# Weight folding, expert transposes and a rounded-halves first norm in a tower kernel on one core

## The edit

- The expert transposes leave the drain of attention; one follows each of 32 main steps of layer 1, and VectorE adds the shared expert while it evicts. For that, layer 1's main pass is written out on TensorE in place of a loop; ScalarE keeps its loop.
- Folding is split: two of the four groups of weights and the vectors go to the drain, what layer 0's input needs stays at the head of the norm, and the other two groups with four of the five sums and one product go between the warm-up steps of layer 0.
- The norm's centring product is two fp32r matmuls: GpSimd rounds a tile into the first half, VectorE subtracts to get the second. GpSimd rounds tile s before it multiplies tile s-9, in one order.

```diff
+        m.cent_r = sb("cent_r", [128, 128], mybir.dt.float32r)
...
-        window_attention(m, buffers)
-        both_layers(m)
+        folding = Folding(m)
+        window_attention(m, buffers, folding)
+        both_layers(m, folding)
...
+            pool.tensor_copy(m.cent_r[:, :], m.const[:, C_CENT64:C_CENT64 + 128])
...
+    FIRST, SECOND = (1, 2), (0, 3)
...
+        self.second_b0 = m.big1[:, 7 * 4 * CHUNKS:7 * 4 * CHUNKS + 128]
+
+    def multiply(self, pe, g, n, bank):
+
+        w, mv, plus = self.jobs[4 * g + n]
+        dst = bank[:, 128 * n:128 * n + 128]
+        if mv is self.ident and not plus:
+            return pe.transpose(dst, w, self.ident)
+        last = pe.matmul(dst, w, mv, start=True, stop=not plus)
+        return pe.matmul(dst, self.ident, mv, start=False, stop=True) if plus else last
+
+    def keep(self, dve, g, bank):
+
+        at = W_FIN0 + 4 * g
+        dve.tensor_copy(self.m.wt[:, at:at + 4, :].rearrange("p n c -> p (n c)"), bank[:, :]).then_inc(self.weights, 1)
+
+    def turn_first(self, pe):
+        m = self.m
+        pe.wait_ge(m.rest_in, m.n_rest)
+        pe.matmul(m.bank[2][:, 0:64], m.rows, self.ident[0:64, 0:64], start=True, stop=True).then_inc(self.small, 1)
+        for g, bank in zip(self.FIRST, m.bank):
+            for n in range(4):
+                last = self.multiply(pe, g, n, bank)
+            last.then_inc(self.turned, 1)
+
+    def keep_first(self, dve):
+        m = self.m
+        dve.wait_ge(self.small, 1)
+        dve.tensor_copy(m.vec[:, :], m.bank[2][:, 0:64]).then_inc(self.small_out, 1)
+        for n, (g, bank) in enumerate(zip(self.FIRST, m.bank)):
+            dve.wait_ge(self.turned, n + 1)
+            self.keep(dve, g, bank)
+
+    def product_first(self, pe, s):
+
+        m = self.m
         if s == 0:
...
-        if 1 <= s <= 2 * groups:
-            g, second = (s - 1) // 2, (s - 1) % 2
...
+            pe.wait_ge(self.weights, 2)
+            product_sums(m, pe, m.bank[2], (D_B0,)).then_inc(self.small, 1)
+        if s == 1:
+            pe.matmul(m.bank[0][:, 0:128], m.wt[:, W_IN, :], m.wt[:, W_B0, :], start=True, stop=True).then_inc(self.small, 1)
+
+    def keep_product(self, dve, s):
+
+        m = self.m
+        if s == 1:
+            dve.wait_ge(self.small, 2)
+            dve.tensor_copy(m.dvec[:, D_B0:D_B0 + 1], m.bank[2][:, D_B0:D_B0 + 1])
+        if s == 2:
+            dve.wait_ge(self.small, 3)
+            for p, slot in enumerate((m.wt[:, W_B0, :], self.second_b0)):
+                half, other = slice(64 * p, 64 * p + 64), slice(64 * (1 - p), 64 * (1 - p) + 64)
+                dve.tensor_copy(slot[half, :], m.bank[0][half, 0:128])
+                last = dve.memset(slot[other, :], 0.0)
+            last.then_inc(self.first_done, 1)
+
+    def beside(self, pe, k, free):
+
+        m = self.m
+        if k == 1:
+            pe.wait_ge(*free)
+        if 1 <= k <= 2:
+            for n in range(2 * k - 2, 2 * k):
+                last = self.multiply(pe, self.SECOND[0], n, m.bank[4])
+            if k == 2:
                 last.then_inc(self.turned, 1)
-        if s == 2 * groups + 2:
-            pe.wait_ge(self.weights, groups)
-            product_sums(m, pe, self.odd, (D_B0, D_C0, D_C1, D_B1, D_OUT)).then_inc(self.small, 1)
-        if s == 2 * groups + 3:
-            for n, w in enumerate((W_B0, W_D0)):
-                last = pe.matmul(self.even[:, 128 * n:128 * n + 128], m.wt[:, W_IN, :], m.wt[:, w, :],
-                                 start=True, stop=True)
-            last.then_inc(self.small, 1)
-
-    def keep(self, dve, s):
...
+        if 3 <= k <= 6:
+            last = self.multiply(pe, self.SECOND[1], k - 3, m.bank[5])
+            if k == 6:
+                last.then_inc(self.turned, 1)
+        if 10 <= k <= 13:
+            if k == 10:
+                pe.wait_ge(self.weights, 4)
+            last = product_sums(m, pe, m.bank[4], ((D_C0, D_C1, D_B1, D_OUT)[k - 10],))
+            if k == 13:
+                last.then_inc(self.small, 1)
+        if k == 14:
+            pe.matmul(m.bank[5][:, 0:128], m.wt[:, W_IN, :], m.wt[:, W_D0, :], start=True, stop=True).then_inc(self.small, 1)
+
+    def keep_second(self, dve):
+        m = self.m
+        for n, g in enumerate(self.SECOND):
+            dve.wait_ge(self.turned, 3 + n)
+            self.keep(dve, g, m.bank[4 + n])
+        dve.wait_ge(self.small, 4)
+        dve.tensor_copy(m.dvec[:, D_C0:D_OUT + 1], m.bank[4][:, D_C0:D_OUT + 1])
+        dve.wait_ge(self.small, 5)
+        dve.tensor_copy(m.wt[:, W_D0, :], m.bank[5][:, 0:128])
+        for slot, scale in ((W_B1, V_LW0), (W_D1, V_LW0), (W_OUT0, V_LW1), (W_OUT1, V_LW1)):
+            last = dve.tensor_scalar(m.wt[:, slot, :], m.wt[:, slot, :], m.vec[:, scale:scale + 1], None, m.ALU.mult)
+        last.then_inc(self.done, 1)
...
+class Experts:
...
+    def __init__(self, m):
+        self.m = m
+        self.turned, self.added = m.sem("experts_turned"), m.sem("experts_added")
+        self.fours = [(l, e) for l in range(LAYERS) for e in range(0, EXPERTS, 4)]
+
+    def turn(self, pe, k):
+
+        m = self.m
+        g, n = (k - 2) // 4, (k - 2) % 4
+        if within(g, len(self.fours)):
+            l, e = self.fours[g]
+            if n == 0:
+                at_least(pe, self.added, g - 1)
+                pe.wait_ge(m.experts_in[l], 32)
+            last = pe.transpose(m.bank[4 + g % 2][:, 128 * n:128 * n + 128], m.experts[:, l, e + n, 0:HID],
+                                m.const[:, C_IDENT:C_IDENT + 128])
+            if n == 3:
+                last.then_inc(self.turned, 1)
+
+    def vector(self, dve):
+        m = self.m
+        for g, (l, e) in enumerate(self.fours):
+            shared = m.vec[:, V_BS0 + l:V_BS0 + l + 1]
+            if e == 0:
+                dve.tensor_scalar(m.experts[:, l, 0:EXPERTS, HID:HID + 1],
+                                  m.vec[:, V_BR + l * EXPERTS:V_BR + (l + 1) * EXPERTS].unsqueeze(2),
+                                  shared, None, m.ALU.add)
+                dve.tensor_copy(m.experts[:, l, EXPERTS, HID:HID + 1], shared)
+                dve.tensor_copy(m.experts[:, l, EXPERTS, 0:HID], m.wt[:, W_S0 + l, :])
             dve.wait_ge(self.turned, g + 1)
+            dve.tensor_tensor(m.experts[:, l, e:e + 4, 0:HID], m.bank[4 + g % 2].rearrange("p (n c) -> p n c", c=128),
+                              m.wt[:, W_S0 + l, :].unsqueeze(1).broadcast_to([128, 4, 128]), m.ALU.add)\
+                .then_inc(self.added, 1)
+
+
+def prepare_route(m, dve):
...
-    dve.wait_ge(route, 6)
-    for l in range(LAYERS):
-        shared = m.vec[:, V_BS0 + l:V_BS0 + l + 1]
-        dve.tensor_scalar(m.experts[:, l, 0:EXPERTS, HID:HID + 1],
-                          m.vec[:, V_BR + l * EXPERTS:V_BR + (l + 1) * EXPERTS].unsqueeze(2),
-                          shared, None, ALU.add)
-        dve.tensor_copy(m.experts[:, l, EXPERTS, HID:HID + 1], shared)
-        dve.tensor_copy(m.experts[:, l, EXPERTS, 0:HID], m.wt[:, W_S0 + l, :])
-        of_layer = m.experts[:, l, 0:EXPERTS, 0:HID]
-        dve.tensor_tensor(of_layer, of_layer, m.wt[:, W_S0 + l, :].unsqueeze(1)
-                          .broadcast_to([128, EXPERTS, 128]), ALU.add)
 
 
...
-            def turn_experts(groups):
...
                     if kind == "drain" and gq == 0:
-                        turn_experts(range(3))
+                        pe.wait_ge(S.shifted, GROUPS_T * TILES)
+                        F.turn_first(pe)
...
-                        for g, (l, e) in enumerate(fours):
-                            dve.wait_ge(S.turned, g + 1)
-                            dve.tensor_copy(m.experts[:, l, e:e + 4, 0:HID],
-                                            m.bank[g % 3].rearrange("p (n c) -> p n c", c=128)).then_inc(S.added, 1)
+                        F.keep_first(dve)
...
-    N, X = FirstNorm(m), FirstMix(m)
+    N, X, E = FirstNorm(m, F), FirstMix(m), Experts(m)
     R0 = Recurrence(m, 0, m.u, m.wide2, N.scaled, lambda c: (c // 4 - WARM_TILE) % TILES + 1)
     R1 = Recurrence(m, 1, m.wide2, m.wide1, X.scaled, lambda c: c // 4 + 1)
+    R0.w_b[1] = F.second_b0
     with m.nc.Block() as block:
         @block.tensor
         def _(pe):
             N.tensor(pe)
-            pe.wait_ge(N.folding.done, 1)
+            pe.wait_ge(F.first_done, 1)
             pe.wait_ge(N.log, N.GROUPS)
             for k in range(WARM):
                 R0.warm_step(pe, k, R0.cleared, R0.summed, R0.stepped)
+                F.beside(pe, k, (N.evicted, TILES))
+            pe.wait_ge(F.done, 1)
             for k in range(COLS):
                 R0.main_step(pe, k)
                 X.between(pe, k)
@@ -1016,7 +1060,9 @@
                 R1.warm_step(pe, k, R1.cleared, R1.summed, R1.stepped)
                 X.beside_next(pe, k, R0)
             X.again_tensor(pe, R0, R1)
-            R1.main_pass(pe, R1.summed, R1.stepped, WARM)
+            for k in range(COLS):
+                R1.main_step(pe, k)
```

(90 more changed lines are left out.)

## The program it belongs to

```python
h = _L0_tok_ref(x, ...)                 # windowed attention, 8x8 windows, 8 heads, 64 features
h = h + _L0_attn_ref(_layernorm(h), ...)   # input product, two tanh recurrences of width 128 with mixing, output product
h = h + _L0_ffn_ref(_layernorm(h), ...)    # 2 layers, one of 16 experts per 64-token row, plus a shared expert

def _layernorm(x, axis=-1, eps=1e-05):
    m = jnp.mean(x, axis=axis, keepdims=True)
    v = jnp.var(x, axis=axis, keepdims=True)
    return (x - m) / jnp.sqrt(v + eps)

# in _L0_attn_ref, for each of two layers l
    bx = x @ B_W[l].T + B_b[l];  dx = x @ D_W[l].T + D_b[l]
    h_t = tanh(h_{t-1} @ A_W[l].T + bx_t)          # 512 steps
    y = hs @ C_W[l].T + C_b[l] + dx
    x = _layernorm(x + y, ln_w[l], ln_b[l])
# in _L0_ffn_ref, for each layer
    h = relu(shared + (h @ Wr[l, route].T + br[l, route]) + h)
```

## Baseline

| stretch of the span (us) | what runs | TensorE busy | VectorE busy | ScalarE busy | GpSimd busy | clock |
|---|---|---|---|---|---|---|
| 235.0 to 246.7 | drain of attention, expert transposes | 7.88 | 8.03 | 4.74 | 0.00 | 1.00 |
| 246.7 to 279.5 | first norm with folding | 31.19 | 16.45 | 14.55 | 10.00 | 0.95 |
| 279.5 to 304.8 | warm-up of layer 0 | 23.92 | 9.63 | 19.38 | 10.55 | 1.00 |
| 480 to 500 | in layer 1's main pass | 19.89 | 0.00 | 12.93 | 0.00 | 1.00 |

### Profiler output for the unedited kernel

One profiled execution on the slowest core, in us unless ns is written; L12 is line 12 of the kernel. 1 busy time (PEld: TensorE's weight loads), 2 busy tenths in 40 slices (PEclk: granted clock), 3 DMA queues, 4 the chain that ended last, 5 costly groups with the idle time before them and its releaser, 6 DMA issues. The chain is left out here.

```text
span 771.0 us, 23143 instructions
## 1 busy us (share of the span) xinstructions
PE 712.3 (92%) x8977; PEld 477.6 (62%) x8977; DVE 460.3 (60%) x748; ACT 446.7 (58%) x857; POOL 264.8 (34%) x284
## 2 busy tenths in 40 slices
PE   5599999999987989999999889997999799899997
PEld 3466666666654569777776878885555233466664
DVE  3589999999997470257758700001788645255555
ACT  2367777777764457443432556664788667444442
POOL 2988888989850252000000000000000077222220
PEclk9899999999999999999999999998999899799999
DMA  3022213331100460022352300000000000011111
GB/s 91 15 82 78 85 42 102 102 100 49 41 17 1 82 135 21 1 58 58 73 89 87 87 12 0 0 0 1 0 1 0 1 0 0 1 42 42 42 42 54
DMA packets 55062, 33.44 MB, mean 43 GB/s; under 512 B 25066, under 2 KB 51288, under 8 KB 55000
## 3 DMA queue, kind: packets, MB, share of 16 engines
q1 hardware_dynamic: 52086, 31.72, 15.9%
q10 hardware_dynamic: 2914, 0.84, 0.5%
HBM read 20.49 MB, written 4.72 MB: 33 GB/s over the span
## 5 line engine op out<-in xcount | busy, mean ns | idle before, releaser
L1557 ACT ACTIVATE big<-bank,dvec 128x128 f32 x256 | 94.0, 368 | 94.7 <-PE bank L1493 86.2
L1499 PE MATMUL bank<-big,wt 128*128 128x128 f32 (+1 forms) x704 | 137.0, 277 | 0.8 <-ACT wt L1119 0.8
L966 POOL CAST halves<-big 128x512 fp32r<-128x512 f32 x16 | 9.8, 611 | 328.7 <-ACT big L955 328.6
L1499 PEld LDWEIGHTS bank<-big,wt 128*128 128x128 f32 x704 | 107.7, 194 | 1.0 <-issue 0.9
L1493 PE MATMUL bank<-big,wt 128*128 128x128 f32 (+1 forms) x504 | 106.7, 294 | 0.4
L1493 PEld LDWEIGHTS bank<-big,wt 128*128 128x128 f32 x504 | 78.9, 192 | 36.1 <-issue 30.8
L770 ACT ACTIVATE big<-bank 128x1024 f32<-128x1024 f32 x64 | 65.6, 1025 | 40.9 <-PE bank L601 40.9
L700 DVE TENSOR_REDUCE big<-bank 128x16 f32<-128x1024 f32 x64 | 77.9, 1218 | 8.9 <-PE bank L588 8.6
L588 PE MATMUL bank<-big 32*64 32x256 f32 x1024 | 71.2, 393 | 11.8 <-POOL big L817 7.4
L703 DVE TENSOR_TENSOR big<-bank,big 128x1024 f32<-128x1024 f32 x64 | 78.3, 1224 | 3.9
L1750 PEld LDWEIGHTS bank<-big 128*128 128x128 f32 x256 | 47.2, 194 | 32.0 <-ACT big L1777 13.7
(11 more groups left out here) (169 smaller groups left out, 1323.5 us busy)
## 6 DMA issues: line engine op xcount, KB each, us to landing
big<-spread_mix SPq DMA_DIRECT2D x16, 512.0 KB, 5.9
big<-big SPq DMA_DIRECT2D x56, 128.0 KB, 2.0
big<-in_x SPq DMA_DIRECT2D x32, 128.0 KB, 2.4
big<-spread_in SPq DMA_DIRECT2D x16, 256.0 KB, 5.8
out<-big SPq DMA_DIRECT2D x32, 128.0 KB, 1.7
experts<-in_L_ffn_Wr SPq DMA_DIRECT2D x4, 512.0 KB, 4.2
const<-in_consts ACTq DMA_DIRECT2D x1, 450.0 KB, 4.3
spread_in<-wt ACTq DMA_DIRECT2D x8, 32.0 KB, 4.2
```

The source lines that it names most:

```text
L1499: pe.matmul(self.bank[g][par], self.w_b[g], x, start=True, stop=False)
L1557: act.activation(self.state_at(k, g), self.bank[g][par], self.m.ACT.Tanh, bias=self.bias).then_inc(ready[g], 1)
```

## Expected

The prediction took TensorE to bound the kernel where the change acts. Its terms, 0 + 4 - 2 + 1 = +3 us, gave 776 us, between 769.5 and 781, with chance 0.52 of slower by over 0.3%.

## On the chip

The edit cost 0.55% of the run time.

The changed kernel takes 779.07 us (776.44 to 782.12) against 775.01 us (772.32 to 778.5) for the kernel before, run alternately with it: a ratio of 1.0055, 95% interval 1.0037 to 1.0072. It is slower by about half a per cent.

| part of the span | before | after | difference |
|---|---|---|---|
| start to the warm-up's first product in layer 0 | 279.9 | 286.8 | +6.9 |
| warm-up of layer 0, to its first main product | 25.3 | 29.9 | +4.6 |
| main pass of layer 0 and warm-up of layer 1 | 150.1 | 150.3 | +0.2 |
| main pass of layer 1, to its count | 75.3 | 70.6 | -4.8 |
| the rest, which the change does not touch | 240.3 | 238.3 | -2.0 |

What follows compares the result with a forecast made beforehand.

Steps and rivals of the forecast that it cites:

- 0 for drain and norm: Drain and norm: starting about 3 us earlier is used up by GpSimd's stops for broadcasts, so 0.
- +4 for the warm-up: Layer 0's warm-up: about 5 us of folding on TensorE, some 0.1 us to spare per 0.96 us step, +4 us.
- -2 for layer 1's main pass: Layer 1's main pass: writing the loop out may give back 0.05 us per step, -2 us; transposes fit the gap.
- +1 for the clock: Norm: a lower clock after TensorE's new idle stretches may cost 1 us.
- The drain ends 3 us earlier: End of attention's drain: without the expert copies on VectorE the norm starts about 3 us earlier.
- A lighter centring product does not shorten the norm: Norm: alone it would finish some 8 us sooner, but GpSimd must multiply tile 0, awaiting the broadcast, before rounding tile 10.
- The stops just use up the 3 us: Norm: GpSimd stops twice, finishes rounding only near 275.5; the last logarithm comes near 280, as before.
- The strongest way to be faster that was named: Layer 1's main pass: written out, steps take 0.96 us instead of 1.12, 10 us less for 64 steps, time 768 us.
- The clock as a bound of its own: Norm, rival theory of the experiments: TensorE at half clock, its 1.2 us product setting about 2.1 us per tile; no chance given.

## Afterwards

### Why the prediction was right in direction, and which terms were mis-sized

The main cause of the loss is the order of work on GpSimd in the first norm. In one instruction stream it rounds tile s and then multiplies tile s-9, and that product waits for a broadcast through DRAM. Rounding of later tiles stands behind the wait, VectorE's subtraction stands behind the rounding, and TensorE's centring product behind both: GpSimd waited 3.81 and 4.75 us for broadcasts, and TensorE stood idle 4.77 and 5.24 us. The norm took 42.9 us where it had taken 33.2. With the products merely 14 tiles behind instead of 9 the last tile's column sums ended 32.2 us after the norm's start instead of 42.3, and the kernel took 774.06 us, level with the kernel before (ratio 0.9994, 0.9972 to 1.0016), where the changed kernel has 1.0055 (1.0037 to 1.0072).

The prediction was slower, 776 us, from a sum of 0 for drain and norm, +4 for the warm-up, -2 for layer 1's main pass and +1 for the clock. Point by point:

- *The drain ends 3 us earlier once the expert copies leave it.* Right: the norm began at 243.9 instead of 246.7 us.
- *A lighter centring product does not shorten the norm, since GpSimd stops twice for broadcasts before it may round on.* Right in mechanism; both stops were there, at the two products named.
- *The stops just use up the 3 us, and the last logarithm stays near 280 us, with 1 us for the clock.* This is the step that was mis-sized most: the warm-up's first product came 6.9 us later than before, where +1 was forecast. The forecast took 1.4 us per tile from VectorE's rows and put the first store at 253.5 us; it went out at 255.47, the second at 260.23, and the broadcasts let GpSimd go on at 263.93 and 272.74 us, not at 261.5 and 268. Until about 254 us the granted clock was 0.50, so the pair of matmuls that centres a tile took 1.20 us, where it took 0.73 at full clock; this points to the half clock as what made the first stores late, but no run gave these first tiles the full clock. Behind the second stop about 1 us more came on top: when GpSimd multiplied, VectorE's subtraction took 1.74 us instead of 0.68 and the rounding beside it 1.07 instead of 0.61, so that the last rounding ended at 281.3 us, not at 275.5.
- *Folding beside the warm-up costs 4 us.* Right in size: 4.6 us; ScalarE waits up to 0.75 us for TensorE in a step with folding beside it, and 0.2 us in four steps without, 6.8 us over this warm-up where it was 1.5. A small part is the half clock of its first products, which the forecast did not have.
- *Writing out layer 1's main pass gives back 2 us and the transposes fit the gaps.* The transposes do fit; the term was too small. The pass went from 75.3 to 70.6 us, and with the pass written out alone in the kernel before, the time was 771.14 us against 775.27, with the same 70.6 us. The forecast had the right place, TensorE's late starts, but it read only 0.05 us of them per step (which over 64 steps is 3.2 us, put down as 2); the step fell by about 0.08 us, and ScalarE's wait for TensorE in the pass from 23.9 to 19.3 us. The strongest way to be faster that was named, steps of 0.96 us, did not come.
- *The clock as a bound of its own.* With an unread extra matmul in the tile slots from the fifth on, the norm's clock rose from 0.62 to 0.71, and the norm with the warm-up took 73.0 us, as without it (72.8); the extra matmuls took TensorE's time themselves. With the later products the first store still went out 11.57 us after the norm's start, as in the changed kernel, and the last column sums ended 10 us sooner all the same. The half clock at the start is thus not what made the stage long. The half clock behind the stops (granted 0.54 from 264 us on) came with them: with the later products the clock was 0.99 from 255 to 271 us.

The errors had opposite signs: about 6 us too little for the norm, against 3 us too little gained in the main pass and 2 us in the unchanged rest of the kernel (240.3 and 238.3 us). In all seven profiles of kernels with the main pass written out this rest took 238.2 to 239.1 us; why is not shown. That the total of +4 us lay close to the forecast +3 is therefore partly luck.

What the rest of the change is worth was a surprise as well. With the centring back in one fp32 matmul and all moved work left where the change put it, the kernel took 772.24 us, ratio 0.9961 (0.9938 to 0.9984). The folding that left the norm, some 11 us of TensorE's busy time there (12.4 us before, 1.3 us left; with overlap, so less in time), hardly shortened it: 32.3 us instead of 33.2. Its trace points to two reasons: the first three tiles ran at half clock (5.46 us instead of 2.81), and ScalarE, whose stores wait for GpSimd's products of four pairs back, was held 2.7 and 1.43 us in the norm and 2.26 us behind it. Lifting that wait beside the later products brought 771.03 us, ratio 0.9937 (0.9904 to 0.9970). The later products alone, at 0.9994, were no faster than the plain fp32 product at 0.9961, so no run here shows the lighter product to pay. The wait for broadcasts thus holds the stage from two sides, and TensorE's work was only the bound in sight.

### What to carry to other kernels

Work that feeds a pipeline must not stand in one engine's order behind work that waits for a slow round trip; if one engine must do both, put the waiting work as many tiles behind as the round trip lasts, by the measured rate of the tiles. Before moving work off the busiest engine, look for the next wait that ends as late: here the norm still took 32.3 us, where it had taken 33.2, after some 11 us of TensorE's busy time had left it. A loop on one engine of a chain of two can be read in the other's waits: here writing it out on TensorE gave 4.8 us in 64 steps, and ScalarE's waits for TensorE fell by 4.6 us.

### What the runs showed of the hardware

- VectorE's subtraction of 128x512 values, both inputs in SBUF, took 0.68 us, and 1.74 us each of the four times it began just behind a GpSimd product of 1.26 us (the first pair at 265.71 and 265.78 us); it ended 0.55 us after the product. The Trainium skill, "SBUF — State Buffer", section "SBUF: two separate sides", says of the port pair that both engines share that it is "an exclusive lock, not a bandwidth split", taken by a VectorE operation with two SBUF inputs or by a GpSimd operation, whichever starts first. The trace agrees roughly: 1.74 us is the 1.19 us left of the product and 0.55 us more, a little less than the 0.68 us that the subtraction takes alone.
- TensorE ran at half clock, 1.2 GHz, at the start of the changed norm (granted clock 0.50 from 243.9 to 254 us). In the kernel before, three fp32 tiles took 2.81 us there, at a granted clock of 1.00; with the fp32 centring in the changed order they took 5.46 us, at 0.50. The idle time ahead does not tell them apart: TensorE stood idle 2.41 us before the last projection and 1.41 us before the first tile in the kernel before, 2.15 and 1.04 us in the other. What differs between these two points is that the kernel before turned expert weights there, in 2.69 us. The Trainium skill, "TensorE: Matmul & The Clock Gate", Part 1, puts it that "the default state is throttled, and activity releases the throttle"; the two rows agree. Here, then, work taken off TensorE just ahead of a stage was followed by slow first products.
- The two kernels with extra matmuls had a gap of 2.53 and 3.04 us inside the first matmul of layer 1's main pass. Its cause stays open.
